# Graph attention layer: projections and attention in one block, and another use of the PSUM banks and of the head sums

**Profile.** One profiled execution on the slowest core, in us unless ns is written; L12 is line 12 of the kernel. 1 busy time (PEld: TensorE's weight loads), 2 busy tenths in 40 slices (PEclk: granted clock), 3 DMA queues, 4 the chain that ended last, 5 costly groups with the idle time before them and its releaser, 6 DMA issues. The chain is left out here.

```text
span 2333.9 us, 50986 instructions
## 1 busy us (share of the span) xinstructions
PE 2289.5 (98%) x20224; PEld 1789.9 (77%) x20224; DVE 1827.7 (78%) x3652; ACT 1914.2 (82%) x2724; POOL 1070.9 (46%) x728
## 2 busy tenths in 40 slices
PE   8999999999999999999899999999999999989997
PEld 4578888888888888888788888888887888756665
DVE  4688888888888888888788888888888888645554
ACT  3499999999999999999799999999999999922221
POOL 5465555555555555553755555555555553000000
PEclk9899999999999999999999999999999999999999
DMA  9832332222322322267432222222222331301110
GB/s 294 249 87 82 85 87 82 82 84 84 85 83 82 87 85 79 83 149 174 114 86 83 83 84 82 86 82 85 85 87 77 87 87 41 94 21 55 55 37 19
DMA packets 161627, 213.05 MB, mean 91 GB/s; under 512 B 18000, under 2 KB 86352, under 8 KB 160880
## 3 DMA queue, kind: packets, MB, share of 16 engines
q1 hardware_dynamic: 160048, 205.46, 30.9%
q0 software_dynamic: 1344, 4.33, 0.6%
HBM read 182.46 MB, written 23.07 MB: 88 GB/s over the span
## 5 line engine op out<-in xcount | busy, mean ns | idle before, releaser
L713 DVE CUSTOM_DVE_ANT_0 exps<-score_ps,mask 128x1024 f32<-128x1024 f32 x1024 | 1227.9, 1218 | 57.5 <-POOLq L141 10.7
L133 POOL TENSOR_SCALAR mask<-adj_part 128x512 bf16<-128x512 int32 x512 | 981.0, 1924 | 264.7 <-DMA adj_part<-in_adj 252.8
L685 ACT ACTIVATE exps<-exps,neg_max 128x2048 f32<-128x2048 f32 x512 | 1021.6, 1998 | 15.7 <-DVE neg_max L724 15.7
L597 PE MATMUL turn_ps<-ident,exps 128*128 128x128 f32 x8192 | 1001.5, 275 | 4.2 <-ACT exps L685 2.3
L597 PEld LDWEIGHTS turn_ps<-ident,exps 128*128 128x128 f32 x8192 | 922.1, 142 | 82.0 <-ACT exps L685 4.1
L672 ACT ACTIVATE turned_sb<-turn_ps 128x512 f32<-128x512 f32 x1536 | 822.3, 597 | 124.4 <-PE turn_ps L597 124.4
L573 PE MATMUL score_ps<-k_stack,q_stack 128*128 128x512 f32 x2048 | 642.6, 425 | 11.1 <-DVE part_max L713 9.2
L617 PE MATMUL ctx_ps<-turned_sb,v_sb 128*32 128x256 f32 x8192 | 468.6, 381 | 0.0
L573 PEld LDWEIGHTS score_ps<-k_stack,q_stack 128*128 128x128 f32 x2048 | 339.0, 191 | 102.5 <-issue 53.7
L617 PEld LDWEIGHTS ctx_ps<-turned_sb,v_sb 128*32 128x32 f32 x8192 | 253.1, 110 | 200.3 <-issue 46.0
L738 DVE COPY turned_sb<-turn_ps 128x512 f32<-128x512 f32 x512 | 353.4, 690 | 40.0 <-PE turn_ps L597 11.2
(11 more groups left out here) (58 smaller groups left out, 672.2 us busy)
## 6 DMA issues: line engine op xcount, KB each, us to landing
adj_part<-in_adj SPq DMA_DIRECT2D x496, 256.0 KB, 2.8
q_stack<-q_halves SPq DMA_DIRECT2D x256, 64.0 KB, 2.4
q_halves<-halves SPq DMA_DIRECT2D x16, 512.0 KB, 5.9
k_stack<-k_halves SPq DMA_DIRECT2D x16, 512.0 KB, 13.8
x_cols<-in_x_T SPq DMA_DIRECT2D x8, 512.0 KB, 8.0
adj_part<-in_adj POOLq DMA_DIRECT2D x16, 256.0 KB, 5.8
k_stack<-direct SPq DMA_DIRECT2D x32, 128.0 KB, 5.6
k_halves<-halves SPq DMA_DIRECT2D x8, 512.0 KB, 6.4
```

The source lines that it names most:

```text
L133: nc.gpsimd.tensor_scalar(mask[buf][:, c * CONV:(c + 1) * CONV], adj_part[c % 2][:, :], 0.0, MASKED, ALU.is_equal, ALU.mult).then_inc(adj_ ...
L597: last = nc.tensor.transpose(turn_ps[n % TURN_BANKS][:, j * P:(j + 1) * P], part[:, kt * P:(kt + 1) * P], ident[:, :])
L685: nc.scalar.activation(exps[s][:, cols], exps[s][:, cols], ACT.Exp, bias=neg_max[:, b, s:s + 1], scale=1.0, accum_out=half_sums[:, b, half ...
L713: nc.vector.tensor_tensor_reduce(out=exps[s][:, part_of(u, k)], in0=score_ps[s][:, :], in1=mask[u // GROUP % 2 * PAIRED + s][:, k * WIDE:( ...
```

**Timings so far.**

| what | value |
|---|---|
| time, median of 3 (lowest to highest) | 2335.37 us (2334.02 to 2336.38) |
| time of the profiled execution, and its span | 2335.68 us, 2333.9 us |
| TensorE matmul busy, share of the span | 2289.5 us, 98% |
| ScalarE busy | 1914.2 us, 82% |
| VectorE busy | 1827.7 us, 78% |
| GpSimd busy | 1070.9 us, 46% |
| busy in 17 us in the middle of attention (600 to 617 us): TensorE, ScalarE, VectorE | 17.00, 15.83, 14.80 us |
| VectorE's one wait for GpSimd's masks between 200 and 2000 us | 10.7 us |
| DMA | 213.05 MB, mean 91 GB/s |

**Task.**

```python
mask = adj.astype(jnp.float32) + jnp.eye(n, dtype=jnp.float32)
q = (h @ Wq.T + bq).reshape(n, N_HEADS, D_K)      # k and v likewise
scores = jnp.einsum('nhd,mhd->hnm', q, k) / jnp.sqrt(jnp.float32(D_K))
scores = jnp.where(mask[None, :, :] == 0, jnp.float32(-1000000000.0), scores)
attn = jax.nn.softmax(scores, axis=-1)
ctx = jnp.einsum('hnm,mhd->nhd', attn, v).reshape(n, D_MODEL)
h1 = _layer_norm(h + ctx @ Wo.T + bo, ln1_g, ln1_b)
ff = jax.nn.relu(h1 @ W1.T + b1) @ W2.T + b2
h2 = _layer_norm(h1 + ff, ln2_g, ln2_b)           # the output
```

**Modification.** The first two stages become one block. The first stage uses the buffers of the second (the exponentials' ring holds the inputs and the keys, the transposed tiles' buffers hold what goes out to DRAM) and its four fill banks. Keys come first; the scores of the first unit stand among the last projections, its exponentials follow, and the copies of its fills wait by buffer for the stores that read it.

In attention there are four fill banks, and all bank uses of a unit go round them: 16 fills, then the turned sums of the unit before, then the weighed sums. The fold by a matmul with a folding matrix becomes two transposes and a VectorE reduction (`add_tiles`). Score passes stand in pairs where some stood alone, and VectorE's and ScalarE's lists are rearranged to fit. The diagonal of the mask is set in place, and no tile of it is loaded.

```diff
-            tg, buf, pair, side = t % TILES, t % EARLY, t // PAIRED, t % PAIRED
-            diag, part, before = (early_diag_in, early_adj_in, 0) if after_part else (diag_in, adj_in, PAIRED)
-            pool.wait_ge(diag, 16 * (t - before) + 16)
-            if t > 0:
-                pool.wait_ge(mask_ready, t)
-            nc.gpsimd.tensor_scalar(mask_diag[:, :], adj_diag[:, :], 0.0, MASKED, ALU.is_equal,
-                                    ALU.mult).then_inc(diag_step, 1)
-            pool.wait_ge(diag_step, 3 * t + 1)
-            nc.gpsimd.affine_select(out=mask_diag[:, :], in_=mask_diag[:, :], compare_op=ALU.not_equal,
-                                    fill=0.0, base=0, pattern=[[-1, P]],
-                                    channel_multiplier=1).then_inc(diag_step, 1)
+            buf, pair, side = t % EARLY, t // PAIRED, t % PAIRED
+            part, before = (early_adj_in, 0) if after_part else (adj_in, PAIRED)
             for c in range(CONVS):
                 pool.wait_ge(part[c % 2], 16 * (CONVS // 2) * (t - before) + 16 * (c // 2) + 16)
                 if t >= EARLY:
...
                                         0.0, MASKED, ALU.is_equal, ALU.mult).then_inc(adj_used, 1)
                 if after_part:
                     after_part(c)
+            show_own_key(pool, t)
+        def show_own_key(pool, t):
             pool.wait_ge(adj_used, CONVS * t + CONVS)
-            pool.wait_ge(diag_step, 3 * t + 2)
-            nc.gpsimd.tensor_copy(mask[buf][:, ds(tg * P, P)], mask_diag[:, :]).then_inc(diag_step, 1)
-            pool.wait_ge(diag_step, 3 * t + 3)
-            pool.sem_inc(mask_ready, 1)
+            diag = mask[t % EARLY][:, ds(t % TILES * P, P)]
+            nc.gpsimd.affine_select(out=diag, in_=diag, compare_op=ALU.not_equal, fill=0.0, base=0,
+                                    pattern=[[-1, P]], channel_multiplier=1).then_inc(mask_ready, 1)
...
-            TURN_BANKS = 3
+            TURN_BANKS = 4
+            SUMS_FILL, WEIGHED_FILL, FILLS_OF_STEP = 16, 17, 18
...
-            fold = sb("fold", [P, DK])
             ctx_cols = sb("ctx_cols", [P, PAIRED * P])
-            ctx_rows = sb("ctx_rows_sb", [P, PAIRED, GROUP, DK])
+            ctx_rows = [sb(f"ctx_rows_sb{i}", [P, PAIRED, GROUP, DK]) for i in range(2)]
             turned_sb = [sb(f"turned_sb{c}", [P, SUB, PAIRED, P]) for c in range(CHUNKS)]
             score_ps = [stage.enter_context(nc.psum_tensor(f"score_ps{s}", [P, WIDE], fp32)) for s in range(PAIRED)]
             turn_ps = [bank(f"turn_ps{i}") for i in range(TURN_BANKS)]
-            ctx_ps = bank("ctx_ps")
...
+            def bank_of(v, n):
+                return turn_ps[(FILLS_OF_STEP * v + n) % TURN_BANKS]
...
+            X_PARTS = ((0, 0), (1, 0), (0, 1), (1, 1), (0, PARTS), (1, PARTS), (0, PARTS + 1), (1, PARTS + 1))
+            ring_part = [[exps[s][:, r * WIDE:(r + 1) * WIDE] for r in range(RING)] for s in range(PAIRED)]
+            x_cols = [ring_part[s][r].rearrange("p (c n) -> p c n", c=KB) for s, r in X_PARTS]
+            direct = [[ring_part[o][2 + j].bitcast(fp32r) for o in range(2)] for j in range(2)]
+            V_RING = 4
+            halves = [[turned_sb[3 * i + o][:, :, :, :].rearrange("p j s n -> p (j s n)").rearrange(
+                "p (r n) -> p r n", r=2).bitcast(fp32r) for o in range(3)] for i in range(2)]
+            v_staged = [turned_sb[6 + r // 2][:, ds(r % 2 * PAIRED, PAIRED), :, :].rearrange(
+                "p j s n -> p (j s n)").rearrange("p (h t d) -> p h t d", h=GROUP, t=SUB) for r in range(V_RING)]
+            adj_whole = [mask[PAIRED + i][:, :].bitcast(i32) for i in range(2)]
...
+                pe.wait_ge(w_in[0], 16)
+                for i in range(KEY_PAIRS):
+                    for b in (2 * i, 2 * i + 1):
+                        pe.wait_ge(x_in[b], 16)
+                        project(key_item(b), 0, 0, b)
+                    halves_of(i)
+                    values(i)
+                for k in range(PARTS):
+                    halves_of(KEY_PAIRS + k)
+                    score(0, k, 0)
+                    score(0, k, 1)
+                for b in range(KEY_PAIRS, BLOCKS - 1):
+                    values(b)
+                score(1, 0, 0)
+                score(1, 0, 1)
+                values(BLOCKS - 1)
...
+                for b in range(KEY_PAIRS, BLOCKS):
+                    halves_of(b)
+                for half in range(2):
+                    for s in range(PAIRED):
+                        exponent(0, half, s)
...
+                for k in range(PARTS):
+                    halves_of(KEY_PAIRS + k)
+                    mask_scores(0, k, 0)
+                    mask_scores(0, k, 1)
+                find_max(0)
+                for b in range(KEY_PAIRS, BLOCKS - 1):
+                    values(b)
+                mask_scores(1, 0, 0)
+                values(BLOCKS - 1)
+            def wait_for_stores(eng, c):
+                if c < 2 * HALVES:
+                    eng.wait_ge(halves_stored[c // HALVES], 16 * HALVES * BLOCKS // 2)
+                else:
+                    for r in range(2):
+                        eng.wait_ge(v_stored[2 * (c - 2 * HALVES) + r], 16 * BLOCKS // V_RING)
...
+                def wait_for_bank(v, n):
+                    before = n - TURN_BANKS
+                    if v == 0 and before < 0:
+                        pe.wait_ge(drained, ITEMS - TURN_BANKS + (ITEMS + n) % TURN_BANKS + 1)
+                        return
+                    if before >= 0 or before + FILLS_OF_STEP < SUMS_FILL:
+                        u = v if before >= 0 else v - 1
+                        k, f = divmod(before % FILLS_OF_STEP, FILLS)
+                        if there(u) and f == BY_DVE:
+                            pe.wait_ge(dve_copied, dve_copies_of(u, k))
+                        elif there(u):
+                            pe.wait_ge(act_copied, act_copies_of(u, k, f))
+                    elif before + FILLS_OF_STEP == SUMS_FILL and v > 1:
+                        pe.wait_ge(summed, v - 1)
+                    elif before + FILLS_OF_STEP == WEIGHED_FILL and v > 0:
+                        pe.wait_ge(ctx_copied, v)
...
-                def fold_tiles(v):
-                    if not there(v):
-                        return
-                    if v == 0:
-                        pe.wait_ge(fold_made, GROUP)
-                    pe.wait_ge(ctx_copied, v + 1)
+                def turn_sums(v):
+                    if not there(v - 1):
+                        return
+                    wait_for_bank(v, SUMS_FILL)
+                    pe.wait_ge(ctx_copied, v)
                     for s in range(PAIRED):
-                        start = (PAIRED + s) * P + v % GROUP * DK
-                        last = nc.tensor.matmul(ctx_ps[:, start:start + DK],
-                                                ctx_cols[:, s * P:(s + 1) * P], fold[:, :], start=True, stop=True)
-                    last.then_inc(folded, 1)
-                for v in range(-2, UNITS + 1):
+                        last = nc.tensor.transpose(bank_of(v, SUMS_FILL)[:, s * P:(s + 1) * P],
+                                                   ctx_cols[:, s * P:(s + 1) * P], ident[:, :])
+                    last.then_inc(ctx_turned, 1)
+                front_tensor(pe, score)
+                for v in range(UNITS + 1):
                     score(v + 1, 1, 0)
-                    turn(v, 0, 0, 1, 2)
                     score(v + 1, 1, 1)
+                    turn(v, 0, 0, 1, 2, 3)
+                    turn(v, 1, 0)
                     score(v + 1, 2, 0)
-                    turn(v, 0, 3)
-                    turn(v, 1, 0, 1)
                     score(v + 1, 2, 1)
-                    fold_tiles(v - 1)
-                    turn(v, 1, 2, 3)
+                    turn(v, 1, 1, 2, 3)
                     turn(v, 2, 0)
                     score(v + 1, 3, 0)
                     score(v + 1, 3, 1)
...
                     turn(v, 3, 0, 1, 2, 3)
                     score(v + 2, 0, 0)
                     score(v + 2, 0, 1)
+                    turn_sums(v)
                     weigh(v)
...
-                for v in range(-1, UNITS):
-                    exponent(v, 0, 1)
-                    exponent(v, 1, 0)
+                front_scalar(act, exponent)
+                for v in range(UNITS):
+                    if v > 0:
+                        exponent(v, 0, 1)
+                        exponent(v, 1, 0)
                     copy(v, 0, 0, 1, 3)
-                    copy(v, 1, 0, 1)
-                    exponent(v, 1, 1)
-                    copy(v, 1, 3)
+                    copy(v, 1, 0)
+                    if v > 0:
+                        exponent(v, 1, 1)
+                    copy(v, 1, 1, 3)
                     copy(v, 2, 0, 1, 3)
                     copy(v, 3, 0, 1, 3)
                     exponent(v + 1, 0, 0)
...
+                def add_tiles(v):
+                    if not there(v):
+                        return
```

(129 more changed lines are left out.)

380 lines of the change are left out of this document (173 added, 207 removed).

**Predicted.** The prediction took DMA engines to bound the first stage and TensorE to bound attention. From 2335 us it took 13 (start), 22 (attention loop) and 3 (middle) to reach 2297 us, range 2275 to 2320.

**After the run.** New time over old: 0.982, so faster.

The kernel takes 2293.31 us (median of four, 2291.62 to 2294.39) beside 2335.01 us before on the same chip: a ratio of 0.982, 95% interval 0.9803 to 0.9837. The forecast was 2297 us. The profiled execution's span went from 2333.9 to 2292.6 us, 41.4 us less before rounding.

The account below looks back on a forecast made before the run.

Parts of the forecast that it names:

- what bounds attention and by which slots it shrinks: Attention loop: TensorE is the limit, busy 17.00 us of 17; its list shrinks by 0.25 us a unit.
- the fold's slot less two transposes: Attention, TensorE's list: a fold slot of 0.37 us gives way to two transposes taking 0.21, saving 0.16 us a unit.
- two lone score passes turned into a pair: Attention, TensorE's list: 0.55 us each alone against 1.01 for the pair, saving 0.09 us a unit.
- the discount on it: Attention loop: waits between full lists eat part of 0.25 us a unit, leaving 0.17, or 22 us in all.
- the start: Before attention: the first copy of turned powers waits for the stores alone, starting near 100 us; about 13 us saved once.
- the middle: Middle of attention: VectorE's single 10.7 us wait for masks shortens by some 3 us, as no diagonal tile is waited for.
- The sum: Whole kernel: 2335 - 13 - 22 - 3 = 2297 us.
- The rival named for the other side: Attention: fourth fill waits for VectorE's copy of weighed sums, costing 0.4 us a unit; 2341 us; chance of slower 0.08.

**Why the sum was right and its terms were not.**

**The main cause.** TensorE is the limit of attention, and the change shortens its list of one unit from 15.03 to 14.76 us; over the 127 steps between the 128 units that is 34.9 of the 41.4 us by which the span fell. By slots, from start to start: the head sums by two transposes instead of a fold by matmul 0.14 us less, two lone score passes made a pair 0.09 less, the run of 28 transposes 0.14 less, all else 0.10 more. Each of the three parts of the change was undone alone in the changed kernel. With the head sums folded by a matmul again, a unit took 14.93 us, 0.17 more. With the old order of score passes, fills and copies it took 14.99 us, 0.23 more. With the new order and each fill waiting as if there were three banks, it took 16.38 us, 1.62 more: the order is only to be had with the fourth bank. These losses are not shares of the 0.27 us: a part put back alone can bring waits that the kernel before did not have.

**Right: what bounds attention and by which slots it shrinks.** The prediction took the fold's slot less two transposes (0.16 us a unit) and two lone score passes turned into a pair (0.09). The run with the fold alone put back measured 0.17, and the pair's slot is 1.03 us for 0.57 + 0.55, 0.09. Its two slots for the sums were each too small, 0.37 and 0.21 us where their place in the changed kernel takes 0.46 and 0.30, and the errors nearly cancel.

**Wrong: the discount on it.** Of these 0.25 us it counted 0.17, or 22 us, "as waits between lists that are that full will eat part of it". Measured are 0.27 us a unit, 34.9 us. Some of the gain was eaten as feared: the four score matmuls in front of the long run of transposes took 1.07 us for 1.01, and their weight loads now wait for VectorE's mask passes in every unit. The waits by engine and line between 200 and 2000 us (in total, times, longest), before:

```profile
PEld score_ps L573 <- DVE part_max L713: 8.9, 4, 8.4
ACT turned_sb L672 <- PE turn_ps L597: 116.6, 359, 7.9
```

and after:

```profile
PEld score_ps L628 <- DVE part_max L769: 34.2, 122, 7.0
ACT turned_sb L730 <- PE turn_ps L664: 63.0, 247, 7.5
```

But a gain stands against it for which the prediction had no term: the run of 28 transposes fell from 3.11 to 2.97 us. The fourth bank is the likely reason, and the prediction gave the bank no term at all. In the changed kernel with the old order, making each fill wait as if there were three banks lengthened this run from 3.03 to 3.34 us, so with three banks the copies hold it up; that the same wait made the 3.11 us of the kernel before is inferred.

The order does something else: it lets ScalarE keep up. With the old order alone put back, ScalarE waited 0.56 us a unit for a fourth fill that stood behind two score passes, and its exponential then kept TensorE's weight loads waiting 0.44 us. Moving the exponential ahead of the copies in that order took this wait away, but a unit then took 15.07 us. Five fills in a row leave no such gap. That wait of TensorE is not in the kernel before, so it is a trap that the new order avoids and no part of the 0.27 us.

**Wrong: the start.** It said that the first copy of turned powers "waits for the stores alone and starts near 100 us", 13 us saved. The copy came at 108.08 us, 5.4 us sooner than before, after 6.77 us of waiting for TensorE's first fill; the last store of keys and queries had landed 13 us before it. The step that failed is the one that made the transfers the only limit of the first stage: TensorE was busy 10.00 of 10 us there as well (80 to 90 us, before). The first unit's scores moved into its list (four groups with slots of 1.32 to 1.33 us), and the value projections of four blocks stand behind them (89.99 to 104.54 us). On top came a stop of 3.31 us at 74 us, as ScalarE waited 9.71 us there for a store, and behind the stop the granted clock fell to 0.50 (80 to 82 us): the eight projections there took 4.83 us, and 3.13 us in a run where the clock stayed at 1.00. Leaving out half of those late value projections shortened the way from their start to the first copy by 6.0 us, and the whole took 2285.97 us: TensorE's list, not the stores, sets the start.

**Nearly right: the middle.** It counted 3 us from the masks that VectorE awaits in the middle, where the second half of the heads begins. That wait fell from 10.7 to 8.9 us, and the two long steps there by 1.5 us (10.3 to 8.8 over common steps). The figure hangs on when the loop arrives: with the fold by a matmul the two steps were 2.2 us over, with half the late value projections left out 6.3. In the two runs whose pace was near that of the kernel before (units of 14.99 and 15.07 us) the wait was 5.5 and 4.2 us. So the masks may well be ready sooner by more than was counted, and the faster loop may lose most of that again by arriving sooner; this is read from single profiles and not shown.

**The sum.** 13 + 22 + 3 gave 38 us, and 5.4 + 34.9 + 1.5 - 0.4 gives 41.4. Two errors of 8 and 13 us with opposite signs met; that 2297 lies so near 2293.3 us is in good part luck.

**The rival named for the other side** (the fourth fill waiting for VectorE's copy of the weighed sums, 0.4 us a unit) did not come about: in one unit of the changed kernel the 20 transposes that follow the weighing and a score group take 2.10 us, 0.105 each, as in the other long runs, so no such wait is in them.

**What to carry to other kernels.**

Where one engine is the limit, count the slots of its list from start to start, and put like work in longer runs. Take off a wait only where it can be named; a general discount for "full lists" was larger than the wait that came, and it hid that a buffer more had a gain of its own. A new order and the buffers it needs are one change: look for the copy that the order puts behind a long instruction, and ask which bank it holds. Work moved into another stage's shadow is free only if the engine that does it is idle there; a stage with transfers at their limit can have its compute engine at the limit too.

**What the runs showed of the hardware.**

- The width of a matmul was not its price. In the same place of the list the fold's two matmuls of 32 columns, four records in the trace, took a slot of 0.46 us, and two transposes of 128 columns, two records, 0.30 us.
- A stop of TensorE cost more than its length. After a stop of 3.31 us the granted clock was 0.50 between 80 and 82 us, and eight projections took 4.83 us; after one of 2.23 us in another run it stayed at 1.00, and the same eight took 3.13 us.
- The mean length of a record says little of its cost: a transpose lasts 273 ns on the page of the profile and costs 0.105 us in a run. The Trainium skill's page "TensorE: Matmul & The Clock Gate", section "Part 4: PE-mode transpose", gives about 275 ns for one of bf16 inside a kernel; the trace agrees with that length for fp32, and shows that it is not the pace.
- VectorE's sum over four strided shares of a bank (256 elements in, 64 out a partition) took 0.42 us, as long as its plain copy of 256 elements from the same banks (0.42 us).
